# DLRM tower: z by place of four, alternating Gram units, and a gather gate of one group instead of two

## The edit

Three things. The z copies write the samples of a tile ordered by their place q in a group of four (q-major), so that the innermost write is contiguous and the innermost read from PSUM is strided; x_t is stored in the same order, and the last copy of y puts the order back. ORDER is rearranged, with the two Gram units of tiles 2 and 3 put apart by other steps. GpSimd waits, before the first gather of a group, for all rows of the group just ahead of it, not of the one two before.

```diff
--- before.py
+++ after.py
@@ -29,9 +29,9 @@
 ORDER = [
     "h h g0:0 h g1:0 h g2:0 h g3:0 h g4:0 h h h",
     "u0:0 g0:1 u1:0 g1-4:1 u0-1:1",
-    "x0 l0-1:0 g0:2 l2-3:0 g1:2 e0 g2-4:2 y0 u0-1:2",
-    "x1 l0-3:1 e1 g0:3 y1 x2 l0-1:2 g1:3 l2-3:2 g2-4:3",
-    "u0-1:3 x3 e2 l0-1:3 y2 l2-3:3 e3 y3",
+    "g0-1:2 x0 l0-1:0 g2:2 l2-3:0 g3:2 e0 g4:2 y0",
+    "u0:2 x1 l0:1 u1:2 l1-3:1 g0:3 e1 g1:3 y1",
+    "x2 l0-1:2 g2:3 l2-3:2 g3-4:3 u0:3 x3 u1:3 e2 l0-1:3 y2 l2-3:3 e3 y3",
 ]
 
 
@@ -68,6 +68,7 @@
     GC = GT * NCOL
     BK = 512
     BG = UG // 2
+    NG4 = P // GB
     assert BG * GC <= BK and B == BK
     NH = len(ONEHOT)
     R8 = 8
@@ -230,6 +231,7 @@
         def wait_z_free(eng, t):
             eng.wait_ge(l1_ps, (t - 1) * NB)
 
+
         def z_copies(t, u):
             bank = GRAM + 2 * (u % 2)
             for q in range(GB):
@@ -237,9 +239,9 @@
                     nq = len(range(r, NCOL, 4))
                     own = q % GT * NCOL
                     src = ps[32 * q:32 * q + SLOTS, bank:bank + 2, 0:BG * GC].rearrange(
-                        "p k (g c) -> p k g c", g=BG)[:, :, :, own + r:own + NCOL:4]
-                    dst = z[32 * r:32 * r + SLOTS, t % 2, 0:nq, u * UB:(u + 1) * UB].rearrange(
-                        "p n (k g b) -> p k g b n", k=2, b=GB)[:, :, :, q, :]
+                        "p k (g c) -> p k c g", g=BG)[:, :, own + r:own + NCOL:4, :]
+                    dst = z[32 * r:32 * r + SLOTS, t % 2, 0:nq, q * NG4 + u * UG:q * NG4 + (u + 1) * UG].rearrange(
+                        "p n (k g) -> p k n g", k=2)
                     yield q, src, dst
 
         def h2_ps(m):
@@ -257,7 +259,7 @@
             for f0, n in GROUPS[g]:
                 src = ps[:, ROT + bank_of(s), m * P:(m + n) * P]
                 if f0 == 0:
-                    yield x_t[:, t], src[:, 0:P]
+                    yield (x_t[:, t].rearrange("p (q g) -> p q g", q=GB), src[:, 0:P].rearrange("p (g q) -> p q g", q=GB))
                 yield emb_t[:, t, :, f0:f0 + n], src.rearrange("p (f b) -> p b f", f=n)
                 m += n
 
@@ -331,16 +333,17 @@
             pool.wait_ge(ids_in, 16)
             for t in range(T):
                 for g, group in enumerate(GROUPS):
-
-                    behind = t * NG + g - 2
-                    if behind >= 0:
-                        pool.wait_ge(rows_in[behind // NG][behind % NG], 16 * sum(a > 0 for a in features(GROUPS[behind % NG])))
-                    for f in features(group):
-                        if f:
-                            pool.indirect_dma_start(
-                                out=rows[:, t, gathered.index(f), :], out_offset=None, in_=tables[f - 1],
-                                in_offset=bass.IndirectOffsetOnAxis(ids_i[:, t, f - 1:f], 0),
-                            ).then_inc(rows_in[t][g], 16)
+                    fetched = [f for f in features(group) if f]
+                    for n, f in enumerate(fetched):
+
+                        if n == 0 and g:
+                            pool.wait_ge(rows_in[t][g - 1], 16 * sum(a > 0 for a in features(GROUPS[g - 1])))
+                        elif n == 0 and t:
+                            pool.wait_ge(rows_in[t - 1][NG - 1], 16 * len(features(GROUPS[NG - 1])))
+                        pool.indirect_dma_start(
+                            out=rows[:, t, gathered.index(f), :], out_offset=None, in_=tables[f - 1],
+                            in_offset=bass.IndirectOffsetOnAxis(ids_i[:, t, f - 1:f], 0),
+                        ).then_inc(rows_in[t][g], 16)
 
         @block.scalar
         def _(act):
@@ -424,7 +427,8 @@
                 elif s[0] == "y":
                     t = s[1]
                     act.wait_ge(y_ps, t + 1)
-                    nc.scalar.copy(y[:, :, t], Y_PS[0:1]).then_inc(y_ready, 1)
+                    nc.scalar.copy(y[:, :, t].rearrange("a (g q) -> a q g", q=GB),
+                                   Y_PS[0:1].rearrange("a (q g) -> a q g", q=GB)).then_inc(y_ready, 1)
 
         @block.vector
         def _(dve):
```

## The program it belongs to

```python
e = jnp.stack([tbl_0[ids[:, 0]], ..., tbl_25[ids[:, 25]]], axis=1)
combined = concatenate([dense[:, None, :], e], axis=1)         # 512 x 27 x 128
inter = einsum('bfd,bgd->bfg', combined, combined)
z = concatenate([dense, inter[:, iu, ju]], axis=1)             # iu, ju: triu_indices(27, k=1)
h = concatenate([z, dense], axis=1)                            # 512 x 607
h = maximum(h @ W_top1 + b_top1, 0)                            # 512 wide
h = maximum(h @ W_top2 + b_top2, 0)                            # 256 wide
y = h @ W_top3                                                 # 512 x 1
```

## Baseline

| What | Value |
|---|---|
| Time, median of 3 runs | 202.89 us (201.34 to 202.96) |
| Time of the profiled execution | 202.75 us |
| Its span | 200.9 us |
| PE busy | 115.4 us, 57% |
| DVE busy | 81.0 us, 40% |
| ACT busy | 79.4 us, 40% |
| POOL (GpSimd) busy | 67.0 us, 33% |
| Chain that ended last: another core or an unknown queue | 35% |
| Chain: z copies on ACT (L408) and on DVE (L484) | 6.8% and 2.6% |

### Profiler output for the unedited kernel

The page is one execution under the profiler, slowest core; times in us unless marked ns, Lnnn a source line. Parts: engine busy times, 40 slices in busy tenths (PEclk is TensorE's granted clock), DMA queues, the critical chain, the costliest instruction groups (busy, mean ns, idle before and its releaser), DMA issues.

```text
span 200.9 us, 2685 instructions
## 1 busy us (share of the span) xinstructions
PE 115.4 (57%) x1038; PEld 95.8 (48%) x1038; DVE 81.0 (40%) x153; ACT 79.4 (40%) x160; POOL 67.0 (33%) x75
## 2 busy tenths in 40 slices
PE   1799202920000390010069999765998968969695
PEld 0376102710000260000056678654987968969694
DVE  3799021612010050001197999393643460115600
ACT  7856105110100300210185986394673573135622
POOL 3777747777777787773000000000000000000000
PEclk9999955695555579555558999997699999999999
DMA  6487621252222128221009400000000000000000
GB/s 197 122 259 207 171 77 52 52 162 55 54 52 52 52 77 235 52 55 39 0 0 311 125 3 0 3 0 7 4 5 8 3 0 3 0 0 5 3 0 0
DMA packets 6304, 12.58 MB, mean 63 GB/s; under 512 B 2545, under 2 KB 3157, under 8 KB 6163
## 3 DMA queue, kind: packets, MB, share of 16 engines
q1 hardware_dynamic: 3971, 7.68, 12.9%
q0 software_dynamic: 2176, 4.46, 8.6%
q10 hardware_dynamic: 144, 0.26, 0.5%
HBM read 11.27 MB, written 0.00 MB: 56 GB/s over the span
## 4 chain that ended last, share of the span: by engine, by line
another core or an unknown queue 35%; PE 33%; ACT 19%; issue 7%; DVE 3%; DMA 2%; SPq 0%; ACTq 0%
PE ps L599 8%; ACT z L408 7%; PE ps L570 6%; PE ps L538 6%; PE ps L541 5%; ACT away L367 3%; PE ps L612 3%; DVE z L484 3%; ACT hot L375 3%; ACT emb_t L400 2%; ACT tab_hi L357 2%; DMA tab<-in_tbl_dram 2%; PE ps L554 2%; ACT emb_t L381 2%
## 5 line engine op out<-in xcount | busy, mean ns | idle before, releaser
L340 POOL DMA_INDIRECT rows<-in_tbl_dram,ids_i x68 | 66.2, 974 | 25.4 <-issue 22.7
L538 PE MATMUL ps<-hot,tab_hi 125*128 125x512 f32 x72 | 35.0, 486 | 55.6 <-ACT emb_t L381 28.3
L457 DVE TENSOR_SCALAR hot<-ps,row_no 125x512 fp32r<-125x512 f32 x54 | 37.6, 745 | 64.7 <-remote 42.3
L538 PEld LDWEIGHTS ps<-hot,tab_hi 125*128 125x128 f32 x72 | 17.3, 240 | 62.1 <-ACT emb_t L381 29.4
L541 PE MATMUL ps<-hot,tab_lo 125*128 125x512 f32 x72 | 33.7, 468 | 0.7 <-issue 0.7
L375 ACT ACTIVATE hot<-away 125x512 fp32r<-125x512 f32 x18 | 10.9, 625 | 45.1 <-remote 41.3
L484 DVE COPY z<-ps 32x112 f32<-32x112 f32 (+1 forms) x64 | 22.0, 344 | 15.0 <-PE ps L570 14.1
L408 ACT COPY z<-ps 32x112 f32<-32x112 f32 (+1 forms) x64 | 22.1, 345 | 12.2 <-PE ps L570 11.4
L570 PE MATMUL ps<-emb_t 128*64 128x52 f32 x512 | 18.6, 240 | 4.1 <-ACT emb_t L400 2.9
L570 PEld LDWEIGHTS ps<-emb_t 128*64 128x64 f32 x512 | 18.1, 157 | 5.2 <-ACT emb_t L400 3.4
L541 PEld LDWEIGHTS ps<-hot,tab_lo 125*128 125x128 f32 x72 | 17.0, 236 | 5.0 <-issue 1.2
(11 more groups left out here) (44 smaller groups left out, 80.2 us busy)
## 6 DMA issues: line engine op xcount, KB each, us to landing
tab<-in_tbl_dram SPq DMA_DIRECT2D x9, 448.0 KB
rows<-in_tbl_dram,ids_i POOLq DMA_INDIRECT x68
w_fold<-w_pair SPq DMA_DIRECT2D x1, 1024.0 KB
w<-in_W_top_dram SPq DMA_DIRECT2D x1, 512.0 KB
tab<-in_tbl_dram SPq DMA_DIRECT2D x9, 52.0 KB
x_rows<-in_r_dense_features_dram ACTq DMA_DIRECT2D x1, 256.0 KB, 2.9
w_x<-in_W_top_dram SPq DMA_DIRECT2D x1, 256.0 KB
h_t<-in_W_top_dram SPq DMA_DIRECT2D x1, 256.0 KB
```

What stands on the lines that cost most here:

```text
L340: pool.indirect_dma_start(out=rows[:, t, gathered.index(f), :], out_offset=None, in_=tables[f - 1], in_offset=bass.IndirectOffsetOnAxis(id ...
L457: nc.vector.tensor_scalar(hot[0:RP, k % OHB], ps[0:RP, IDV + n % 2, :], row_no[0:RP, c:c + 1], None, ALU.is_equal).then_inc(hot_dve, 1)
L538: nc.tensor.matmul(bank, tab_hi[0:RP, n % SPLIT, c], one_hot, start=c == 0, stop=False)
```

## Timing with the edit

The kernel now needs 22.9% less time.

The changed kernel takes 156.61 us (median of four runs, 155.12 to 157.04); the kernel before, run beside it, takes 202.93 us (201.34 to 203.40). The ratio is 0.7715, 95% interval 0.7649 to 0.7781: faster by 23%.

A forecast was written before the change was run, and what follows sets the result against it. Until about 95 us the kernel was taken as bound by one-hot lookups stalled while GpSimd issues gathers back to back. 203 - 10 (lookups) - 5 (z copies) - 1 (Gram order) = 187 us, range 165 to 214 us.

The forecast's parts named there:

- what a pause gives back: One-hot lookups on ScalarE and VectorE: pauses between gather groups shorten stalls, lookups end between 100 and 127 us; 10 us off.
- the best case that it allowed: One-hot lookups: if pauses reset the growth of the gaps, they end at about 100 us.
- Gathers end near 130 us: GpSimd's gathers: a pause before each of 19 groups, 2 to 2.5 us each, ends them 38 to 45 us later.
- Still before tile 3 is wanted: GpSimd's gathers: though ending later, near 130 us, they still finish before tile 3 is needed.
- z copies: z copies out of PSUM: without the 512-byte SBUF stride, about 90 of 363 ns go; 5 us off the chain's 18.9 us.
- 1 us for the order: Gram units at the end of the kernel: alternating them hides another 1 us.
- The way to slower: Pauses do not help, engines stall until the last gather, lookups end 38 us later: 235 us; chance of slower 0.23.

## Afterwards

### Why the prediction was wrong

The direction was right: faster. The size was not: 187 us, with a range of 165 to 214 us, against 156.61 us.

**The main cause of the outcome** is the gate of GpSimd's gathers. With it alone, old layout and order kept, the kernel took 157.17 us against 202.44 us; with layout and order alone it took 195.63 us. Without breaks, GpSimd's stream of indirect gathers (one per 1.25 us) kept ScalarE and VectorE from running instructions that had nothing left to wait for; with a break before each group the nine lookups in whole tables (one-hot matrices times the table) end at 57.3 us and not at 127.7 us. It is the break and not the wait for rows that does it: with the old gate and 2.8 us of fills on GpSimd before each group the kernel took 171.53 us. Nor is it the bytes: with rows of 64 bytes in place of 512 the gaps stayed, and the kernel took 206.87 us.

**The step that failed: what a pause gives back.** The prediction took 13 us per lookup near the one pause of the old trace as the best to be had and put the end of the lookups between 100 and 127 us, 10 us off the total. Measured is about 5 us per lookup and an end at 57.3 us, 43 us ahead of the best case that it allowed. The 13 us came from a stretch around a single pause, with stalls of 2 to 7 us before and after (the two stores on either side of it are even 17 us apart, at 15.75 and 32.68 us); it said what one break does, not what a break every 6 to 10 us does. The size of the term was 10 us; with the gate alone it is 45 us net. Even with the old gate and only 0.5 us of fill between groups the lookups ended at 56.5 us and the kernel took 176.05 us.

There was also a loop that the prediction did not look for. It is read from the traces and was not isolated. Early, when tables load, rows land 4 to 6 us behind their issue, so the gate makes GpSimd pause; that keeps the lookups going, and they call for the next table. In the old kernel the gate was two groups wide; the lookups stalled, no table was called for, rows landed fast, the gate bound once (an idle of 2.5 us) and never again.

**Gathers end near 130 us: right in sum.** The last is issued at 131.0 us, 38.9 us later than before, against a forecast of 38 to 45 us (19 times 2.5 us is 47.5, not 45). The single wait was not of the size taken, 2 to 2.5 us: most are 1.8 to 1.9 us in quiet times, and four are 3.7 to 5.1 us while tables load. That the two average out at 2.4 us was luck. The Trainium skill, "DMA: Bandwidth & Descriptors", section "Anatomy of one DMA — SWDGE (gpsimd) path", puts a DMA from GpSimd at about 2.0 us and its bytes over 436 GB/s; by it a gather of 64 KB would take an estimated 2.15 us. The chain of the changed kernel has 2.45 to 2.6 us from the start of the last issue to landing when no table loads, some 0.3 to 0.5 us more than that, and 4.4 to 5.8 us beside the table loads.

**"Still before tile 3 is wanted": the wrong tile was asked.** Once the lookups end at 57 us, tile 2 waits: its last rows land at 104.0 us, and 55% of the span's chain is landing and issuing of gathers. What comes behind the lookups took 24.2 us longer than before, by this and to a small part by Gram matmuls held up while gathers run (2.8 us of idle without a releaser in the chain).

**z copies: the size per copy was about right, its worth was not.** A quarter off was forecast; 363 ns became 245 ns on ScalarE (a third) and 358 ns became 265 ns on VectorE (a quarter). The 5 us, and 1 us for the order, were to come off the total. With the old gate the two are worth 6.8 us, close to the 6 us of the forecast. With the new one they are worth nothing measurable (157.17 against 156.61 us), as tile 2's rows set the time up to 104 us. The sum added terms that share one path with a term that moves the path. The Trainium skill, "SBUF — State Buffer", section "Specifications (TRN2)", says that SBUF wants at least two accesses to each 16-byte line, and that each step to a new line pays a penalty. The old copies stepped by 512 bytes in SBUF and the new ones write neighbours; the fall from 363 to 245 ns agrees, though the steps of the reads from PSUM changed too and no run separates the two.

**The way to slower** (every engine stalled to the last gather, 235 us) did not come; but a mild form of it is in the kernel that had at most three gathers on their way and no breaks once the tables were in: a Gram unit crawled until the last gather, and the kernel took 183.68 us.

### What to carry to other kernels

If two or more engines sit idle with their semaphores long satisfied while GpSimd issues indirect DMAs back to back, try a break between groups of them: here a wait for the rows of the group just issued was enough, and the DMA engines did not have to be busy for it to matter. Then look at what the breaks delay. Gains on different engines add only if they are on the path that is left when the largest has been taken.

### What the runs showed of the hardware

- A stream of indirect gathers from GpSimd, 128 rows each and one per 1.25 us, holds up instructions on TensorE, ScalarE and VectorE that have no wait left: idle stretches of up to 17.1 us on VectorE and 14.9 us on ScalarE in the kernel before, and one matmul per 2.80 us in the kernel with at most three gathers on their way. There the starts of the held matmuls are 0.70 us or a multiple of it apart. The DMA engines are some 20% busy in such a stream, and near 0% with rows of 64 bytes, with gaps as long (16.2 us on ScalarE). GpSimd's own fills (2.8 us in one stretch) do no such thing.
- The effect outlasts the gathers: behind the last one TensorE ran a matmul per 0.70 us up to 110 us, with the last gather issued at 102.5 us, in the kernel with at most three gathers on their way, and in the kernel before ScalarE had one more gap of 4.3 us, to 100.4 us.
- VectorE shares SBUF ports with GpSimd by the Trainium skill, "SBUF — State Buffer", section "Who interferes with whom", which gives ScalarE and TensorE ports of their own. Here ScalarE (14.9 us before one store) and TensorE (one matmul per 2.80 us) are held up as VectorE is, so the shared ports do not explain it. What does was not found. The Gram matmuls wait for no semaphore within a unit, so late semaphores alone do not explain it either; the supply of instructions, and what GpSimd does on the chip to issue a gather, are open, and no run tells them apart.
- With the gaps gone TensorE's granted clock stays at its full level, 2.4 GHz, to slice 16 of 40; in the kernel before it stood at 0.50, which is 1.2 GHz, from 50 to 70 us, a stretch in which TensorE, idle since 41.3 us, began again only at 68.5 us.
